# Products that nobody reads in front of ten TensorE waits of a pipelined decoder layer

### What is the reference?

```python
x = _layernorm(x + _L0_attn_ref(x, L0_attn_weight), axis=-1)
x = _layernorm(x + _L0_xattn_ref(x, ctx_1024, ctx_1024, Wq, bq, Wk, bk, Wv, bv, Wo, bo), axis=-1)
x = _layernorm(x + _L0_ffn_ref(x, wqkv, q_scale, k_scale, wo, ln_g, ln_b, w1, b1, w2, b2), axis=-1)

def _layer(x, wqkv, qs, ksc, wo, lg, lb, w1, b1, w2, b2):      # twice in _L0_ffn_ref
    q, k, v = to_heads of split(shift_token(x) @ wqkv, 3)        # 8 heads of 64
    q, k = rotary_xpos(l2norm(q) * qs, l2norm(k) * ksc)
    x = x + local_attention(q, k, v) @ wo                        # softmax in windows of 64
    h = (h - mu) / jnp.sqrt(var + 1e-05) * lg + lb               # h = shift_token(x)
    a, g = jnp.split(h @ w1 + b1, 2, axis=-1)
    return x + (a * jax.nn.gelu(g, approximate=False)) @ w2 + b2
```

### What does the change do?

A new letter W stands 11 times in TensorE's sequence for the first iterations and 43 times in that for the last. Each W is one bf16 product of the 128 x 128 identity with `hot_b` (512 columns), written to a PSUM bank that no stage uses at that time; nothing reads it. The other letters and their order are the same, and no other engine's sequence changes.

```diff
 ORDER_TENSOR = (
-    ("SZSZSZSSSZSSSSSSSSSCCZSZCC...
+    ("SZSZSZSSSZSSSSSSSSWWWWWWWWWWWSCCZSZCC...
...
-     "CEDEMAEAMEOOAAOBNBAABDDBBNBDEEDPDDEMEPMEOOEPOBNBNBPBPBBEEPEEEENNPPP"))
+     "CEDEMAEAMEOOAAOBNBAABDDBWWWWWWWBNBDEEDPDDEMEPMEOOEPOBNBWWWNBPBPWWWWWWBBWWEEWWWWWWWWWWWWPEEWWEWWENWWWWWWWNPPWWP"))
+            def fill_gaps(steps, first):
+
+                for n in range(steps):
+                    if first == 0:
+                        pe.wait_ge(made_first, 2)
+                        pe.wait_ge(SELF.z_ready, STEP)
+                        spare = LOC[1].b1
+                    else:
+                        pe.wait_ge(LOC[0].resid, STEP * (B - 1 if n < EARLY_GAPS else B))
+                        spare = SELF.b1
+                    nc.tensor.matmul(spare, ident_b[:, :], hot_b[:, :, :], start=True, stop=True)
+                    yield
```

More of the change, by code:

```diff
@@ L52 @@
 Z_LAG = tuple(STEP * (SKEW[letter] - SKEW["S"]) for letter in "AB")
+EARLY_GAPS = 7
 SETS = ((0, 3), (3, 3), (6, 3), (9, 3), (12, 3), (15, 1))
@@ L73 @@
 ORDER_TENSOR = (
-    ("SZSZSZSSSZSSSSSSSSSCCZSZCCSZCCSZCSCSCCSCSCCSSCSSCSCLSAASCAACSZZZSCCAZSASSCCDDCSSCCCSSCCCSSDCDSCDCSDMAAMAOOCAOC"
-     "SBZBSCZBSCABSASSZZDCSSCDBBSCSCCCEECCCSSDDSCDCSDCEMEEMAOEONAAONSBPPBAPBZZSCBCSAZASZSSCCDDBBCSSCEECSSCCCDSSDCCDC"
-     "SDSCEEMCECME"),
+    ("SZSZSZSSSZSSSSSSSSWWWWWWWWWWWSCCZSZCCSZCCSZCSCSCCSCSCCSSCSSCSCLSAASCAACSZZZSCCAZSASSCCDDCSSCCCSSCCCSSDCDSCDCSD"
+     "MAAMAOOCAOCSBZBSCZBSCABSASSZZDCSSCDBBSCSCCCEECCCSSDDSCDCSDCEMEEMAOEONAAONSBPPBAPBZZSCBCSAZASZSSCCDDBBCSSCEECSS"
+     "CCCDSSDCCDCSDSCEEMCECME"),
     ("ONAOAONABPSPBABPZSCZBSACAZSDSCSDCZSSCCBBSSCEECCCSDDSSDCCCSDEEMCCECME"),
     ("ONAOAONASPBPABSBPZZSCBACSZSSCCAZSCSCDDBCBSSCCEECSDCCCDSSCCDECSEDEMAEAMNOOAAONBPPBBPAACBCDCDCBBCCECECCCDCCCDCCD"
-     "CEDEMAEAMEOOAAOBNBAABDDBBNBDEEDPDDEMEPMEOOEPOBNBNBPBPBBEEPEEEENNPPP"))
+     "CEDEMAEAMEOOAAOBNBAABDDBWWWWWWWBNBDEEDPDDEMEPMEOOEPOBNBWWWNBPBPWWWWWWBBWWEEWWWWWWWWWWWWPEEWWEWWENWWWWWWWNPPWWP"))
 ORDER_VECTOR = (
@@ L439, in decoder_kernel, with stages @@
         N_PREP_P = 5
-        def stages(eng, orders, self_stage, cross_stage, attention_head, attention_tail, mlp_head, mlp_tail, self_values=None, prepare_local=None, gelu_table=None, exp_table=None):
+        def stages(eng, orders, self_stage, cross_stage, attention_head, attention_tail, mlp_head, mlp_tail, self_values=None, prepare_local=None, gelu_table=None, exp_table=None, fill_gaps=None):
             def placed(letter, v):
@@ L471, in together @@
                     parts["L"] = before_local()
+                if fill_gaps is not None:
+                    parts["W"] = fill_gaps(order.count("W"), first)
                 for letter in letters:
@@ L840, in mlp_tail @@
                 yield
+            def fill_gaps(steps, first):
[9 more added lines that the diff above has]
+                    yield
             stages(nc.tensor, ORDER_TENSOR, self_stage, cross_stage, attention_head, attention_tail, mlp_head, mlp_tail,
-                   self_values=self_values, prepare_local=prepare_local)
+                   self_values=self_values, prepare_local=prepare_local, fill_gaps=fill_gaps)
         @block.scalar
```

### What did one profiled run look like?

One profiled execution on the slowest core, in us unless ns is written; L12 is line 12 of the kernel. 1 busy time (PEld: TensorE's weight loads), 2 busy tenths in 40 slices (PEclk: granted clock), 3 DMA queues, 4 the chain that ended last, 5 costly groups with the idle time before them and its releaser, 6 DMA issues. The chain is left out here.

```text
span 1368.4 us, 41673 instructions
## 1 busy us (share of the span) xinstructions
PE 1293.9 (95%) x13496; PEld 907.8 (66%) x13496; DVE 1068.8 (78%) x3190; ACT 978.5 (72%) x2688; POOL 760.4 (56%) x843
## 2 busy tenths in 40 slices
PE   4999999999999999999999999999999999999874
PEld 2566666777766677776667777666777766676653
DVE  3667888888888888888888888888888888888652
ACT  2357777777787777778777777877777787777763
POOL 1135665555666555566655556665555666555642
PEclk9799999999999999999999999999999999999986
DMA  5000000000000000000000000000000000000000
GB/s 167 11 6 2 6 8 7 6 2 6 6 6 4 6 6 2 6 6 6 4 6 6 2 6 6 6 4 6 6 2 6 6 6 4 6 5 4 4 1 6
DMA packets 21042, 12.44 MB, mean 9 GB/s; under 512 B 4700, under 2 KB 19846, under 8 KB 20998
## 3 DMA queue, kind: packets, MB, share of 16 engines
q1 hardware_dynamic: 18790, 8.04, 2.1%
q10 hardware_dynamic: 2208, 3.84, 0.8%
HBM read 9.78 MB, written 2.10 MB: 9 GB/s over the span
## 5 line engine op out<-in xcount | busy, mean ns | idle before, releaser
L1276 POOL TENSOR_TENSOR local_rn<-local_sc,half_neg 128x8 f32<-128x8 f32 x128 | 210.8, 1647 | 69.5 <-DVE local_sc L1127 69.5
L1297 POOL TENSOR_TENSOR local_e<-local_e,local_rd 128x512 f32<-128x512 f32 x128 | 133.0, 1039 | 197.5 <-DVE local_rd L1144 197.5
L938 ACT ACTIVATE local_e<-local_ps,local_bias,local_rn 128x128 f32<-128x128 f32 x512 | 228.9, 467 | 13.5 <-DVE local_bias L1140 13.4
L665 PE MATMUL self_ps<-self_z,self_e 128*128 128x129 f32 x1024 | 146.1, 285 | 2.5 <-ACT self_e L865 1.3
L687 PE MATMUL local_ps<-wz,self_kT 128*128 128x512 f32 x256 | 138.0, 624 | 5.7 <-ACT self_kT L871 5.6
L1059 DVE SCALAR_TENSOR_TENSOR self_y<-self_ps,self_rd,self_y 128x128 f32<-128x128 f32 x448 | 133.0, 344 | 9.5
L665 PEld LDWEIGHTS self_ps<-self_z,self_e 128*128 128x128 f32 x1024 | 127.4, 193 | 11.7 <-DVE self_y L1059 2.3
L1280 POOL TENSOR_TENSOR local_cosp<-local_cosp,local_sinp 128x512 f32<-128x512 f32 x64 | 81.2, 1269 | 86.7 <-DVE local_sinp L1119 86.6
L1135 DVE TENSOR_REDUCE local_m<-local_ps 128x4 f32<-128x512 f32 x128 | 87.9, 686 | 39.3 <-PE local_ps L586 38.6
L918 ACT ACTIVATE local_sq<-local_ps 128x512 f32<-128x512 f32 x128 | 75.9, 593 | 47.7 <-PE local_ps L747 43.1
L938 ACT ACTIVATION_READ_ACCUMULATOR local_e<-local_ps,local_bias,local_rn 128x1 f32 x512 | 109.6, 214 | 0.0
(11 more groups left out here) (175 smaller groups left out, 3312.5 us busy)
## 6 DMA issues: line engine op xcount, KB each, us to landing
self_xin<-x SPq DMA_DIRECT2D x32, 64.0 KB, 1.8
cross_cin<-ctx_in SPq DMA_DIRECT2D x32, 64.0 KB, 1.8
out<-local_out SPq DMA_DIRECT2D x32, 64.0 KB, 1.6
wqkv_s<-wqkv ACTq DMA_DIRECT2D x2, 768.0 KB, 9.7
wz<-w_heads ACTq DMA_DIRECT2D x4, 256.0 KB, 5.9
w_r<-w ACTq DMA_DIRECT2D x2, 341.0 KB, 11.5
con<-consts SPq DMA_DIRECT2D x1, 640.0 KB, 6.6
wo_s<-wo ACTq DMA_DIRECT2D x2, 256.0 KB, 10.8
```

The source lines that it names most:

```text
L665: last = nc.tensor.matmul(bank[:, 129 * j:129 * j + 129], s.e[:, h0 + j, :], s.z[:, h0 + j, :], start=True, stop=True)
L938: nc.scalar.activation(s.e[:, a, p, :], bank[:, 128 * p:128 * p + 128], ACT.Exp, bias=s.bias[:, a, p:p + 1], scale=s.rq[:, a, p:p + 1], ac ...
L1276: nc.gpsimd.tensor_tensor(s.rn[:, heads], s.sc[:, heads], half_neg[:, 0:LH], ALU.pow).then_inc(done, STEP)
L1297: nc.gpsimd.tensor_tensor(s.e[:, a, :, :], s.e[:, a, :, :], s.rd[:, a, :].unsqueeze(2).to_broadcast([128, LH // 2, 128]), ALU.mult)\
```

### How long did it take before?

| what | before |
|---|---|
| median of 3 runs | 1372.78 us (1372.36 to 1375.51) |
| the profiled execution, its time | 1370.2 us |
| its span | 1368.4 us |
| TensorE (PE) busy | 1293.9 us, 95% |
| VectorE (DVE) busy | 1068.8 us, 78% |
| ScalarE (ACT) busy | 978.5 us, 72% |
| GpSimd (POOL) busy | 760.4 us, 56% |
| mean granted TensorE clock | 0.98 |

### Faster or slower?

New time over old: 0.9961, so close to no change.

| | before | after |
|---|---|---|
| median | 1372.49 us (1371.08 to 1375.51, 8 runs) | 1367.11 us (1365.17 to 1370.62, 8 runs) |
| ratio to before | | 0.9961, 95% interval 0.9948 to 0.9974 |
| span of the profiled execution | 1368.4 us | 1363.4 us |
| mean granted clock | 0.98 | 0.991 |
| TensorE (PE) busy | 1293.9 us | 1298.9 us |

The kernel is 5.4 us faster, and its profiled spans are 5.0 us apart. The page of after, TensorE's granted clock in its 40 slices.

What follows compares the result with a forecast made beforehand. The single sample's chain across the engines was taken to bound the kernel's ends. Gains of 5.0 (end), 1.7 (1306 to 1315 us) and 1.3 (32 to 40 us) sum to 8.0, less 0.7: 1365.5 us, range 1361.5 to 1370.5.

Steps and rivals of the forecast that it cites:

- What the end gives: From 1345.08 us on: 13.5 us of half-clock products halve, 6.7 go, about 1.7 of it hidden, 5.0 us gained.
- What the products cost: In the filled waits: 0.2 us per unread product, 12 taking 2.5 of 4.43 us, none delaying real work at full clock.
- The stretch at 1306 to 1315 us: 4.5 us of products there; some 4 us go, ScalarE's exponentials and GpSimd hold half, 1.7 us stay.
- each follows a long idle time: At the ends: three half-clock TensorE stretches (0.57, twice 0.50) follow idle times of 3.45, 2.66 and 4.43 us.
- so I expect the clock to stay full: In the filled waits: at most 1.9 us stays idle, less than the waits the drops followed, so no drop.
- That the longest wait decides at the end: Last stretch: its half clock, 0.50, follows the 4.43 us idle time, to be filled by 12 products.
- The first group: At 32 to 40 us: about 3 us of TensorE work go, VectorE and first loads hide half or more, 1.3 stay.
- 0.7 us taken off for a drop elsewhere: Whole kernel: 0.7 us subtracted from the 8.0 us sum for a clock drop that comes back elsewhere.
- The other side: If the clock falls anyway, products take 0.4 us each and overrun the waits: about 1375 us; slower was given 0.03.

Runs made afterwards that it cites:

- the first four kernels: Against the whole change: all 54 products cut to one column, 1373.63 us; only the last 36, 1368.33; only the first 11, 1371.37; only the second 7, 1372.25.

### Why was the prediction right in the sum and wrong in two of its steps?

The forecast was 1365.5 us, the time is 1367.1, a gain of 5.4 us where 7.3 were forecast. The main cause: before, TensorE runs at half clock from the long wait at 1341 to 1345 us to the end of the kernel, where its products and those of the other engines wait for each other in turn; products that nobody reads, put into the waits, keep the clock up, and the last 23.3 us become 18.6. With the products of the last eight waits alone the kernel takes 1368.33 us, ratio 0.9967 (0.9949 to 0.9985); with all 54 in place but of one column each, 1373.63 us, ratio 1.0001 (0.9985 to 1.0018).

- **What the end gives: right.** Forecast was that 13.5 us of products at half clock halve and that 5.0 us of the difference stay. The products take 7.8 us after and not 6.7, and the two traces show 4.72 us less in the stretch; with the products of the last eight waits alone the gain in the time is 4.5 us by the ratio. The output projection of layer 1's attention took 2.08 us before and 1.16 after, the last MLP product 1.65 and 0.93. The trace before had more half clock in this stretch than any other: the kernels with only the first 11 or only the next 7 products have it at half for 10.1 of the 16.8 us from the product behind the longest wait to the last product, that before for all of 18.9.
- **What the products cost: right.** Forecast was 0.2 us each and no delay. Twelve take 2.76 us, 0.23 each, and leave 1.73 us of the wait of 4.43. The Trainium skill, "TensorE: Matmul & The Clock Gate", section "Wait — 56ns, not 53.3ns?", has one such product every 215.7 ns at full clock and every 426.7 ns at half; by these the twelve are 2.6 us at full clock, an estimate that the trace's 2.76 agrees with.
- **The stretch at 1306 to 1315 us, forecast at 1.7 us: wrong, it gave nothing.** The step that failed is "each follows a long idle time", and with it "so I expect the clock to stay full". With seven products in that wait alone the kernel took 1372.25 us, ratio 1.0002 (0.9985 to 1.0019): the clock was up behind the filled wait and fell 3.2 us after the last of them, behind waits of 1.15 and 0.74 us. In a kernel without these seven, but with the same work before them, the clock was also up after the whole wait of 2.67 us and fell at the same place; between two fixed products around the stretch it is 30.55 us with them and 30.57 without. So here the fall was not avoided by filling the long wait. The whole change has it too, with the clock at 0.66 from 1310 to 1315 us.
- **That the longest wait decides at the end: wrong.** The forecast set the fall of the last stretch down to the wait of 4.43 us. The twelve products in it alone gave 0.9994 (0.9983 to 1.0005), the 24 in the short waits around it 0.9974 (0.9961 to 0.9988). What the short waits do is in two parts. Behind: six traces have the product that ends the longest wait at half clock, and in four of these full clock is back 3.1 to 3.5 us after its start. In two of the four there is no unread product in any of the last eight waits, and in the other two the first one behind the wait began at most 0.5 us before the rise, so the rise is not shown to be theirs. The 13 products behind the wait held the clock: with them it stayed full to the last product, and without them it fell again at an empty wait of 2.42 us. Ahead of the longest wait, five of the seven traces without the 11 products there have a fall that costs 1.1 to 1.6 us, in which the scores product takes 2.08 us instead of 1.16; none of the three with them has it, which makes it likely that they prevent it and, with three traces, no more. The forecast for the end held because all eight groups were there. The Trainium skill, "TensorE: Matmul & The Clock Gate", section "HAM oscillation — how this bites in real kernels", describes a kernel whose products start at half clock after each wait. The trace before agrees for its wait of 4.43 us (the product behind it took 1.65 us, at full clock 0.94); but after a wait of 2.67 us a product ran at full clock in one kernel (0.66 us), and in others the clock fell with no wait over 0.75 us close ahead.
- **The first group, forecast at 1.3 us: about right in the traces, not settled by the times.** That the clock stays full behind it held in one of two traces: with the 11 products alone it did, and in the whole change it fell some 2 us later than before and for 3.4 us instead of 6.9. The two traces with it need 1263.5 and 1264.1 us from the second sample's start to a fixed product near the end, the eight without it 1264.8 to 1267.3. The 11 products alone gave a ratio of 0.9985 (0.9968 to 1.0002).
- **0.7 us taken off for a drop elsewhere: the size was met by luck.** The profiled execution of the whole change has a fall at 1297 us that the one of before has not, and it lost 0.7 us between 1260 and 1345 us. But four traces without full-size products in the first two places have that fall too, so nothing shows that the change causes it. Between two fixed products around it these four need 31.8 us, and the five traces that lack the fall 30.6 to 31.0.
- **The other side, that products at half clock hold real work up: no.** In one trace of the kernel with only the twelve in the longest wait they began at half clock and took 4.46 us; the product behind them started 5.07 us after the start of the mask products ahead of them, and that is what four traces with the mask products at half clock and the wait empty, or with products of one column in it, have too.

By the two profiled executions, 5.0 us apart, the sum is 4.7 at the end, 1.0 at the start, nothing in the middle and 0.7 lost, where 5.0, 1.3, 1.7 and 0.7 were forecast. Most of what is missing from the 7.3 us is the middle stretch. The range was wide, it held every gain from 2 to 11 us, so the missing middle stretch could not put the time outside it.

### What carries over to other kernels?

Where a pipeline empties and TensorE waits for other engines between its products, look at the granted clock of each stretch: at half clock the products here took some 1.8 times as long, and unread products in the waits took that back, with 512 columns each; with one column they gave nothing. Fill the short waits along the whole thin stretch and not the longest one alone: here the clock also fell with no long wait ahead, and once up again it fell at an empty wait of 2.42 us. For the wait of 2.66 us that was filled by itself, with short empty waits behind it, the gain was nothing. And take more than one trace of each kernel before you lay a fall or a rise of the clock to the change: several stood in kernels with and without the products.

### What did the runs show of the hardware that was not expected?

The clock falls at different places in executions of the same instructions. At 1297 us and at 1281 to 1284 us it fell in some traces and not in others, with no wait over 0.75 us close ahead. The same attention product in the kernel with products of one column and in that with the last 36, timeline of TensorE, one fence each:

```profile
1282.01 1.94 PE L717 MATMUL cross_ps<-cross_e,con 128*32 128x128 f32 x32 [0.22 <-ACT cross_e L881]
```

```profile
1282.43 1.08 PE L717 MATMUL cross_ps<-cross_e,con 128*32 128x128 f32 x32 [0.65 <-ACT cross_e L881]
```

The first rise of the clock varies too, and it is likely the largest part of the scatter between runs. In the kernels with the 13 products behind the longest wait and with the 24, whose first 28 us are the same instructions:

```profile
18.39 1.13 PE L611 MATMUL self_ps<-self_qm,self_kT 32*128 32x512 f32 x4 [0.43 <-ACT self_negT L875]
```

```profile
18.37 2.08 PE L611 MATMUL self_ps<-self_qm,self_kT 32*128 32x512 f32 x4 [0.43 <-ACT self_negT L875]
```

Both begin the product at the same time; in the second it takes 2.08 us, as it does at half clock, and the second sample starts 4.3 us later (at 36.74 us instead of 32.48). Three of the ten traces are of this kind, though the clock column of the windows reads 1.00 there up to 30 us in both; the durations tell it, the column doesn't. The 35 times of the kernel before beside the first four kernels fall into 23 from 1367.7 to 1372.8 us and 12 from 1375.5 to 1377.2 us, apart by about as much; that these are the early and the late rises is likely, but only the profiled executions have a trace. This scatter is why gains of 1 to 2 us stay open here after twelve runs.
